# Decoder layer with routed experts: quad loads regrouped over two queues, an eight-step row ring, earlier down weights, another opening

### What is the reference?

```python
x = x + attn(layernorm(x))                    # 16 heads of 16, causal softmax
x = x + xattn(layernorm(x), ctx)              # softmax over a 256 x 256 energy
flat = layernorm(x).reshape(1024, 256)
logits = flat @ router_w                      # 64 experts
topk = top_k(logits + router_bias, 4)         # weights: softmax scores of the four, to a sum of 1
g = silu(einsum('nd,edf->nef', flat, wg)); u = einsum('nd,edf->nef', flat, wu)      # F = 64
routed = einsum('ne,nef,efd->nd', comb, g * u, wd)
shared = sum over 2 experts of (silu(flat @ swg) * (flat @ swu)) @ swd
x = x + routed + shared
```

### What was edited?

- Two of the 16 quads in a load become two, four and four more: five groups of quads, each loaded by four transfers of 32 partitions. The first two groups are issued half by SyncE and half by ScalarE, the third by SyncE, the last two by ScalarE between its steps. The last expert weights stay on SyncE, behind the third group.
- The ring of tile rows has eight steps instead of four; its later half takes the place of the first quads.
- The down weights are issued one by one during the last batch's attention instead of together behind it.
- TensorE begins with 72 fillers and has more before and in the quad steps; q and k precede v; the context weights' turn comes later. Some of GpSimd's memsets move ahead of the first norm, some constants behind the third, the ones beside v and the diagonals (L1594) to VectorE.

```diff
-GROUP = 8
+GROUP = 16
 STEPS = GROUP // 2
+Y_SLOTS = 8
 PT_SLOTS = 8
 
 SCALAR_STACKS = (1, 3, 6)
 SKIPPED = 32768
 COOLING = 140
+WARM = (14, 14, 10)
+FIRST_WARM = 72
+QUAD_LOADS = ((0, 2), (2, 4), (4, 8), (8, 12), (12, 16))
...
-ln1_stats.0 ln1_apply.0 x_weights x_turn.0 v.0 qk.0.0 split.0.0 v_copy.0 stack_parts.0.0 ln1_stats.1 qk.0.1 split.0.1 ln1_apply.1
+ln1_stats.0 ln1_apply.0 x_turn.0 qk.0.0 split.0.0 qk.0.1 stack_parts.0.0 v.0 v_copy.0 ln1_stats.1 split.0.1 ln1_apply.1
...
         quad_rows = loop_part(NQ * ROW).rearrange("p (s r) -> p s r", s=NQ)
-        tile_rows = loop_part(GROUP * ROW).rearrange("p (s r) -> p s r", s=GROUP)
+        late_rows = loop_part(GROUP // 2 * ROW).rearrange("p (s r) -> p s r", s=GROUP // 2)
+        tile_rows = [(late_rows if j < STEPS // 2 else quad_rows)[:, 2 * j % (GROUP // 2):2 * j % (GROUP // 2) + 2, :] for j in range(STEPS)]
...
+        quads = rows_dram.rearrange("(n x s) d -> x s n d", x=4, s=N)
+
+        def load_quads(eng, g, parts):
+
+            n0, n1 = QUAD_LOADS[g]
+            for x in parts:
+                eng.dma_start(quad_rows[x * QUAD:(x + 1) * QUAD, n0:n1, :], quads[x, 0:QUAD, n0:n1, :]).then_inc(quad_here[g], 16)
...
+            def load_down(i):
+                e0, h = i // 2 * 16, i % 2
+                sp.dma_start(down_w[h * F:(h + 1) * F, e0:e0 + 16, :], wd[e0:e0 + 16, :, h * P:(h + 1) * P].rearrange("e f n -> f e n")) \
+                    .then_inc(dw_in, 16)
+
             paced = {(0, 1): 0, (0, 7): 1, (1, 1): 2, (1, 6): 3}
+            down_at = {("probs", B - 1, 2): 0, ("probs", B - 1, 5): 1, ("probs", B - 1, 8): 2, ("probs", B - 1, 11): 3,
+                       ("wo", B - 1): 4, ("ln2_turn", B - 1): 5, ("xattn", B - 1): 6, ("ln3_turn", B - 1): 7}
             for s in ORDER:
+                if s in down_at:
+                    if s[0] == "probs":
+                        sp.wait_ge(probs_used, s[1] * HEADS + s[2] + 1)
+                    else:
+                        misc_wait(sp, s)
+                    load_down(down_at[s])
...
-            sp.wait_ge(pv_done, B * NG)
-
-            for e0 in range(0, E, 16):
-
-                for h in range(2):
-                    sp.dma_start(down_w[h * F:(h + 1) * F, e0:e0 + 16, :], wd[e0:e0 + 16, :, h * P:(h + 1) * P].rearrange("e f n -> f e n")) \
-                        .then_inc(dw_in, 16)
-
-            quads = rows_dram.rearrange("(i x s) d -> i x s d", x=4, s=N)
-
-            def load_quad(n):
...
-            for n in range(NQ // 2):
-                load_quad(n)
+            for g in range(2):
+                load_quads(sp, g, range(2))
+            load_quads(sp, 2, range(4))
             misc_wait(sp, ("sh_down", B - 1))
             load_experts(4)
-            for n in range(NQ // 2, NQ):
-                load_quad(n)
...
                     turned_by, taken_by = nc.sync.to_reg(s + QS - STEPS + 1), nc.sync.to_reg(s - STEPS + 1)
                     sp.wait_ge(turned, turned_by)
                     sp.wait_ge(pair_here, taken_by)
+                elif j >= STEPS // 2:
+
+                    for m in range(2):
+                        sp.wait_ge(y_sent[(2 * j + m) % Y_SLOTS], 16)
                 for m in range(2):
                     for x in range(2):
-                        sp.dma_start(tile_rows[x * SLOT:(x + 1) * SLOT, 2 * j + m, :], rows_dram[bass.ds(at[2 * m + x], SLOT), :]) \
+                        sp.dma_start(tile_rows[j][x * SLOT:(x + 1) * SLOT, m, :], rows_dram[bass.ds(at[2 * m + x], SLOT), :]) \
...
             pe.wait_ge(ident_ok, 1)
+            keep_busy(0, FIRST_WARM)
...
-                        pe.wait_ge(qkv_in, 48)
+                        pe.wait_ge(qkv_in, 32)
...
+            def warm(n):
+                for _ in range(n):
+                    pe.matmul(y_b[0][:, 0:P], spare, spare, start=True, stop=True, skip_group_check=True)
+
+            warm(WARM[0])
             for s in range(QS):
                 quad_turn(s)
+                if s < 2:
+                    warm(WARM[s + 1])
...
+            for i in range(2):
+                eng.wait_ge(row_sent[i], 16 * NT * TOP // 2)
+            for g in range(2):
+                load_quads(eng, g, range(2, 4))
             for s in range(QS):
                 if s >= 2:
                     quad_keep_h(s - 2)
                 if s >= 1:
                     quad_silu(s - 1)
+                    if s < 5:
+                        load_quads(eng, 3 + (s - 1) // 2, range((s - 1) % 2 * 2, (s - 1) % 2 * 2 + 2))
...
+            for v in v_ones:
+                V.memset(v[:, :, :, DK:32], 1.0).then_inc(v_ones_ok, 1)
...
+                if s == 0:
+                    misc_wait(eng, ("sh_up", B - 1, HC - 1))
+                else:
                     quad_hidden(s - 1)
+                for i in range(2 * s, 2 * s + 2):
+                    n = (2 * (i // TOP) + 1) * TOP + i % TOP
+                    V.tensor_scalar(diag[i], ident[:, :], pair_weight[:, n:n + 1], None, ALU.mult).then_inc(diag_ok, 1)
...
+            G.memset(mask_b[:, :, :], 0.0)
+            G.memset(empty_row[:, 0:D], 0.0)
+            G.memset(empty_row[:, D:D + 1], float(SKIPPED))
+            G.memset(empty_row[:, D + 1:ROW].bitcast(I32), SKIPPED)
+            then(G.tensor_copy(ident_b[:, :], ident[:, :]))
+            eng.sem_inc(empty_ok, 1)
+            then(G.affine_select(out=mask_b[:, :, :], in_=mask_b[:, :, :], pattern=[[0, 2], [-1, P]], compare_op=ALU.is_ge, fill=MASKED,
+                                 base=0, channel_multiplier=1))
+            for st in stacks:
+                then(G.memset(st[96:99, 1, :, :], -1.0))
+            eng.sem_inc(consts, 1)
...
-                    if norm == 1:
+                    if s == ("ln1_stats", 2):
                         constants()
-                        empties()
                         iotas()
...
-            misc_wait(eng, ("sh_up", B - 1, HC - 1))
-            eng.wait_ge(chose_ok, B)
-            for i in range(NT * TOP // 2):
-                n = (2 * (i // TOP) + 1) * TOP + i % TOP
-                ins = G.tensor_scalar(diag[i], ident[:, :], pair_weight[:, n:n + 1], None, ALU.mult)
-            ins.then_inc(diag_ok, 1)
```

More of the change, by code:

```diff
@@ L38 @@
 COOLING = 140
+WARM = (14, 14, 10)
+FIRST_WARM = 72
+QUAD_LOADS = ((0, 2), (2, 4), (4, 8), (8, 12), (12, 16))
 ORDER_OF_WORK = """
-ln1_stats.0 ln1_apply.0 x_weights x_turn.0 v.0 qk.0.0 split.0.0 v_copy.0 stack_parts.0.0 ln1_stats.1 qk.0.1 split.0.1 ln1_apply.1
+ln1_stats.0 ln1_apply.0 x_turn.0 qk.0.0 split.0.0 qk.0.1 stack_parts.0.0 v.0 v_copy.0 ln1_stats.1 split.0.1 ln1_apply.1
 stack_parts.0.1 stack.0.0.0.0 stack.0.0.0.1 stack.0.0.1.0 stack.0.0.1.1 stack.0.1.0.0 stack.0.1.0.1 stack.0.1.1.0 stack.0.1.1.1 scores.0.0
 scores.0.1 x_turn.1 scores.0.2 scores.0.3 qk.1.0 scores.0.4 scores.0.5 split.1.0 scores.0.6 scores.0.7 stack_parts.1.0 scores.0.8 qk.1.1
-scores.0.9 ctx_turn.0 split.1.1 scores.0.10 scores.0.11 stack.1.0.0.0 stack.1.0.0.1 scores.0.12 scores.0.13 stack.1.0.1.0 scores.0.14
+scores.0.9 x_weights ctx_turn.0 split.1.1 scores.0.10 scores.0.11 stack.1.0.0.0 stack.1.0.0.1 scores.0.12 scores.0.13 stack.1.0.1.0 scores.0.14
 stack_parts.1.1 stack.1.0.1.1 ctx_qk.0 scores.0.15 m_parts.0 ln1_stats.2 v.1 v_copy.1 stack.1.1.0.0 stack.1.1.0.1 m_turn.0 stack.1.1.1.0
@@ L299, in decoder_layer @@
         row_sent = [sem(f"row_sent{i}") for i in range(2)]
-        quad_here = [sem(f"quad_here{i}") for i in range(NQ // 2)]
+        quad_here = [sem(f"quad_here{i}") for i in range(len(QUAD_LOADS))]
         row_here = [sem(f"row_here{i}") for i in range(STEPS)]
         up_staged, down_staged, slot_ok = sem("up_staged"), sem("down_staged"), sem("slot_ok")
+        v_ones_ok, v_in = sem("v_ones_ok"), sem("v_in")
         ln3_ok = sem("ln3_ok")
-        y_sent = [sem(f"y_sent{i}") for i in range(GROUP)]
+        y_sent = [sem(f"y_sent{i}") for i in range(Y_SLOTS)]
         (turned, xt_here, gu_done, sil_here, h_here, h_turned, ht_here, y_done, y_here, pair_here) = map(sem, (
@@ L351, in _ @@
                     for i, w in enumerate((wq, wk, wv)):
-                        sp.dma_start(w_qkv[:, :, i * D:(i + 1) * D], w.rearrange("(c p) n -> p c n", p=P)).then_inc(qkv_in, 16)
+                        sp.dma_start(w_qkv[:, :, i * D:(i + 1) * D], w.rearrange("(c p) n -> p c n", p=P)).then_inc(qkv_in if i < 2 else v_in, 16)
             sp.dma_start(x_w[:, 0, :], xwq).then_inc(xw_in, 16)
@@ L389, in _ @@
                         load_experts(1)
-            sp.wait_ge(pv_done, B * NG)
-            for e0 in range(0, E, 16):
-                for h in range(2):
-                    sp.dma_start(down_w[h * F:(h + 1) * F, e0:e0 + 16, :], wd[e0:e0 + 16, :, h * P:(h + 1) * P].rearrange("e f n -> f e n")) \
-                        .then_inc(dw_in, 16)
-            quads = rows_dram.rearrange("(i x s) d -> i x s d", x=4, s=N)
-            def load_quad(n):
-                sp.dma_start(quad_rows[:, n, :], quads[n, :, 0:QUAD, :]).then_inc(quad_here[n // 2], 16)
```

(56 more changed lines are left out.)

### Where does the old version spend its time?

The page is one execution under the profiler, slowest core; times in us unless marked ns, Lnnn a source line. Parts: engine busy times, 40 slices in busy tenths (PEclk is TensorE's granted clock), DMA queues, the critical chain, the costliest instruction groups (busy, mean ns, idle before and its releaser), DMA issues.

```text
span 330.3 us, 8594 instructions
## 1 busy us (share of the span) xinstructions
PE 274.2 (83%) x2976; PEld 215.3 (65%) x2976; DVE 198.5 (60%) x584; ACT 156.6 (47%) x396; POOL 149.7 (45%) x206
## 2 busy tenths in 40 slices
PE   0798998998999999988976979748399877786975
PEld 0576676587778877876765868636276665564964
DVE  1076796787798878766746585723036656574053
ACT  2133146676767589567742343003045756666001
POOL 3970112332431255548802547485246746566300
PEclk9999999999999999999997999967699999999799
DMA  8700963912650058201399412257455444441295
GB/s 250 239 2 1 172 104 64 170 29 69 175 162 5 9 157 250 90 20 58 69 256 219 113 66 80 64 135 218 148 162 155 140 118 129 127 121 66 83 359 213
DMA packets 48624, 41.83 MB, mean 127 GB/s; under 512 B 4595, under 2 KB 45508, under 8 KB 48588
## 3 DMA queue, kind: packets, MB, share of 16 engines
q1 hardware_dynamic: 43456, 32.30, 38.9%
q0 software_dynamic: 3840, 8.43, 7.3%
q10 hardware_dynamic: 1292, 0.62, 0.9%
HBM read 27.54 MB, written 15.79 MB: 131 GB/s over the span
## 4 chain that ended last, share of the span: by engine, by line
PE 36%; DVE 18%; SPq 17%; DMA 11%; issue 9%; POOL 5%; ACT 2%; ACTq 1%; DVEq 0%; POOLq 0%
SPq L429 8%; DMA rows_scratch<-sb_gate_up,sb_pos_i 3%; PE ps_m L494 3%; PE ps_m L454 3%; DMA sb_gate_up<-y_scratch 3%; POOL rows_scratch L1587 3%; DMA sb_attention_or_down<-rows_scratch 3%; SPq L373 3%; PE ps_m L503 3%; PE ps_m L661 3%; SPq L403 3%; DVE sb_m_raw L1194 2%; DVE sb_attention_or_down L1185 2%; PE ps_m L626 2%; PE ps_p L724 2%
## 5 line engine op out<-in xcount | busy, mean ns | idle before, releaser
L1587 POOL DMA_INDIRECT rows_scratch<-sb_gate_up,sb_pos_i x32 | 32.7, 1022 | 18.7 <-issue 7.5
L1602 POOL DMA_INDIRECT y_scratch<-sb_flat,sb_pair_i x32 | 31.7, 991 | 18.9 <-ACT sb_flat L1034 10.8
L1194 DVE TENSOR_REDUCE sb_m_raw<-ps_s 128x3 f32<-128x384 f32 x64 | 33.1, 553 | 10.9 <-PE ps_s L533 9.1
L715 PE MATMUL ps_s<-sb_ident,sb_attention_or_down 128*128 128x128 f32 x96 | 19.2, 328 | 23.0 <-DMA sb_attention_or_down<-rows_scratch 22.3
L1396 DVE COPY sb_attention_or_down<-ps_s 128x512 f32<-128x512 f32 x24 | 16.6, 692 | 30.4 <-PE ps_s L715 30.4
L715 PEld LDWEIGHTS ps_s<-sb_ident,sb_attention_or_down 128*128 128x128 f32 x96 | 13.8, 208 | 29.2 <-DMA sb_attention_or_down<-rows_scratch 22.8
L919 ACT ACTIVATE sb_attention_or_down<-ps_p 128x384 f32<-128x384 f32 x64 | 29.2, 486 | 7.6 <-PE ps_p L553 4.3
L1544 POOL TENSOR_TENSOR sb_rstd<-sb_mv,sb_neg_half 128x2 f32<-128x2 f32 x12 | 8.6, 716 | 49.1 <-DVE sb_mv L1134 49.1
L1578 POOL TENSOR_SCALAR_AFFINE_SELECT sb_attention_or_down<-sb_attention_or_down 128x512 f32<-128x512 f32 x32 | 20.4, 648 | 19.3 <-ACT sb_attention_or_down L919 19.1
L1602 POOL DMA_INDIRECT y_scratch<-sb_flat,sb_attention_or_down x16 | 15.8, 990 | 18.0 <-ACT sb_flat L1034 15.3
L1025 ACT COPY sb_attention_or_down<-ps_m 128x256 f32<-128x256 f32 x24 | 9.0, 373 | 23.9 <-PE ps_m L732 23.4
(11 more groups left out here) (220 smaller groups left out, 701.7 us busy)
## 6 DMA issues: line engine op xcount, KB each, us to landing
rows_scratch<-sb_gate_up SPq DMA_DIRECT2D x4, 1032.0 KB, 12.4
sb_attention_or_down<-rows_scratch SPq DMA_DIRECT2D x64, 64.5 KB
sb_gate_up<-in_L_ffn_wg SPq DMA_DIRECT2D x8, 512.0 KB, 5.3
sb_gate_up<-in_L_ffn_wu SPq DMA_DIRECT2D x8, 512.0 KB, 4.2
sb_attention_or_down<-in_L_ffn_wd SPq DMA_DIRECT2D x8, 512.0 KB, 10.3
sb_gate_up<-y_scratch SPq DMA_DIRECT2D x8, 512.0 KB, 7.4
sb_attention_or_down<-rows_scratch SPq DMA_DIRECT2D x16, 129.0 KB
sb_xres<-in_x SPq DMA_DIRECT2D x4, 256.0 KB, 4.7
```

Source lines behind the costliest of these rows:

```text
L715: ins = pe.transpose(xt_b[s % 2][:, (2 * m + c) * P:(2 * m + c + 1) * P], data[:, c, :], ident[:, :])
L1194: V.reduce_max(m_raw[:, h, :], score_banks[n % 2][:, 0:3 * P].rearrange("p (a b) -> p a b", a=3), AX.X) \
L1587: G.indirect_dma_start(rows_dram, bass.IndirectOffsetOnAxis(pos_i[:, n:n + 1], 0), fills[:, T % 2, kk, :], None) \
L1602: G.indirect_dma_start(y_dram, bass.IndirectOffsetOnAxis(places, 0), y_out[:, j, :], None, bounds_check=bound, oob_is_err=False).then_inc( ...
```

### What were the times without the change?

| | |
|---|---|
| median of 3 runs | 333.0 us (331.34 to 334.83) |
| the profiled execution, its own time | 332.09 us |
| span of the profile | 330.3 us |
| granted TensorE clock, mean | 0.963 |
| PE busy | 274.2 us (83%) |
| DVE busy | 198.5 us (60%) |
| ACT busy | 156.6 us (47%) |
| POOL busy | 149.7 us (45%) |
| DMA moved | 41.83 MB, mean 127 GB/s |
| chain: PE, DVE, SPq, DMA | 36%, 18%, 17%, 11% of the span |

### Faster or slower?

Run time went down by 6.1%.

The changed kernel takes 313.07 us (median of 4 runs, 312.19 to 314.72) against 333.91 us of the kernel before (a fourth run moves its median from 333.0), a ratio of 0.9387 with a 95% interval of 0.9309 to 0.9465: 20.8 us less. The profiled execution took 313.5 us, with a span of 311.6 us instead of 330.3.

A forecast was written before the change was run, and what follows sets the result against it. The prediction took SyncE's full queue of loads to bound the expert stage. From 333.0 us it took 14 us for that stage, 1 us for the opening and 0 for the down weights: 318 us, range 310 to 326.

The forecast's parts named there:

- What bounds the stage: Expert stage from 211 us: SyncE's full queue of loads sets the end, the tile loads taking 3.49 us a step.
- When the tile loads begin: SyncE's queue, no quad loads behind the weights: tile loads begin near 228 us instead of 240.5, 12.5 us earlier.
- What the ring is worth: Tile-row ring of eight steps: no issue gets cheaper, but a wait of about 1.8 us leaves SyncE's queue.
- The down weights: Down-weight loads, spread over the last batch's attention: they were not waited for, so 0 us.
- TensorE and GpSimd follow: Tile steps: TensorE can follow, having waited at most steps; GpSimd's sends need 2.55 us a step, under 3.49.
- The opening: Kernel start: q and k no longer behind v, memsets of 7.07 us delay the first turn some 2.5 us; -1 us.

### Why was the prediction right, and where its steps were not?

The forecast was 318 us, 310 to 326; 313.07 was measured. What limits the stage was named rightly and the time fell inside the range, but three terms of the sum were wrong, and that they still gave a near total is partly luck.

- **What bounds the stage: right.** The forecast said that SyncE's queue of loads sets the expert stage. The queue falls from 17% of the chain to 1%. The main cause of the gain is that this queue is free for the 64 tile loads at 217.71 us instead of 240.50, with a ring that is deep enough to fill ahead. With the old quad loads put back alone the kernel took 329.15 us, 16.1 us more; with the ring of four steps put back alone 323.46, 10.4 us more. The two depend on each other and don't add up: with the old loads TensorE has caught up with the queue after six tile steps, since issuing one step takes 3.43 us, against TensorE's pace of 2.5 us when rows are there.
- **When the tile loads begin: mis-sized.** The step "its tile loads should begin near 228" counted 12.5 us for the second half of the quads leaving the queue, and left the first eight loads and the weights as long as they were. It also left out the gap of 1.9 us between the last quad load and the first tile load (238.64 to 240.50), 1.5 of which stayed. The loads and the weights shrank too, from 7.23 to 4.21 us and from 9.5 (218.42 to 227.95) to 4.7, and the rows were sent 3.9 us sooner; the start came 22.8 us earlier. About half of that is the form of the loads. With all of them on SyncE's queue in the old order, but in groups of 32 partitions, the tile loads began at 225.87 us and the kernel took 317.47, against 237.04 and 329.15 with the old form: 11.2 us of the start and 11.7 us of the kernel's time for the form. Sharing the quad loads with ScalarE is worth a further 8.2 us of the start and 4.4 us of the time. The old loads kept the DMA engines at a flat busy share of 0.2; the new ones alone, on two queues, reach 0.5 to 0.9. The Trainium skill's page "DMA: Bandwidth & Descriptors" has a rule for that in its section "Why a DMA increments its semaphore by 16 and not by 1": a transfer uses the largest number of engines up to 16 that divides the slowest dimension on both sides. For four expert regions outermost that is four of 16, an estimate of 0.25 as the share by that page; the trace agrees with its 0.2. The same page of the Trainium skill says under "Rules for kernel authors" that spreading transfers over issuing engines gives no bandwidth and saves issue time only. SyncE issues 12 loads fewer here, which fits; but until 211.4 us two queues also moved more, 117 to 253 GB/s against 85 to 144 from one, and no run tells the issue time from the rate.
- **What the ring is worth: wrong.** The step "the eight-step ring makes no issue cheaper, but takes a wait of about 1.8 us out of the queue" read the ring's worth from the kernel before, where the queue was late and so seldom stopped by the ring. Its first half holds: the 64 loads take 55.81 us before and 56.56 after. But once the queue is early, a ring of four stops it for 12.8 us, and the steps go back to 3.44 us; with eight it runs on while TensorE does the quads. That is the 10.4 us.
- **The down weights: wrong.** "The down weights were not waited for: 0" looked at who waits for these loads, not at what they hold up. In one burst they delayed the landing of a send of rows in the chain, to 8.21 us before and 9.54 with the burst put back; spread out, the longest in that part of the chain is 5.55. With the burst put back alone the first quad load came 8.1 us later and the kernel took 318.74 us, 5.7 us more.
- **TensorE and GpSimd follow: right, up to a limit.** The tile steps are 2.62 us, the last turn waits for no rows, and the sends keep up. But GpSimd has no room left: with the gaps between them two sends take 2.61 us, all of the step. Where rows were at hand in the runs with the old loads and with the ring of four, TensorE's steps came 2.5 us apart, so 2.62 need not be its own limit. No run makes the sends shorter, and which of the two engines sets the step stays open.
- **The opening: not shown.** The first turn came 2.6 us later, as forecast (12.69 instead of 10.12), behind 7.07 us of memsets that moved the first norm's deviation from 5.50 to 10.51, and the first scores are 1.2 us later rather than earlier; with the old opening alone the kernel took 314.21 us, which can't be told from 313.07.

The luck is in how these misses meet. The start of the tile loads, the ring and the down weights were each far too small in the sum (12.5 us for 22.8, 1.8 for 10.4, none for 5.7), but their worths overlap and don't add up. The loads ended 22.0 us earlier (274.27 instead of 296.31) where 14.3 were forecast; of that the last tile turn kept 19.5 and the span 18.7, because a step on TensorE and GpSimd takes 2.6 us even when its rows are there.

What was not tried by itself: the fillers in the quad steps and the diagonals on VectorE. The granted clock was 1.00 (the 2.4 GHz level) instead of a mean of 0.65 over both levels from 215 to 222 us, where TensorE before had stood idle 3.63 us ahead of its turn at 216.91. But TensorE then waits 5.78 us for rows at 226.46, for quad loads of ScalarE that are in flight beside the tile loads, and GpSimd sits idle 7.29 us before its send at 231.93. So what the fillers gained ahead of that could not reach the end by way of TensorE, and what the diagonals on VectorE are worth is not shown.

### What carries over to other kernels?

When a queue of transfers bounds a stage, look at what keeps the queue: besides the number of issues, a low DMA busy share while the loads run (0.2 here) points to their form, and reordering the loop so that a long dimension is outermost can be worth more than a second issuing engine (11.7 us against 4.4 here). A deeper ring took at most a wait of 1.8 us away where the producer was late and was worth 10 us once it was early, so value the two changes together. A large load that nobody waits for can delay a small transfer in the chain (9.54 us to land beside the burst, 5.55 in the same part of the chain without it); spread it over a stretch where the DMA engines are idle. And when a queue stops being the bound, look for the engine that comes next: here GpSimd's sends fill the whole step.

### What did the runs show that was not expected?

- The issue of a transfer took longer behind slow loads: the same four weight loads of 512 KB took 9.8 us in SyncE's queue (214.17 to 223.98) behind quad loads of the old form and 4.2 us (213.02 to 217.23) behind the new ones.
- A burst of eight 512 KB loads on SyncE's queue held up an indirect send from GpSimd's queue: it took 9.54 us to land, at a DMA busy share of 1.09 to 1.15.
